# Gated delta-rule layer with a ternary FFN: blocks turned by TensorE instead of by transposing DMAs, and three further edits

**Profiler page.** How to read it: one execution, slowest core, us unless ns; L and a number is a source line. 1 busy time by engine, 2 the same in 40 slices (tenths; PEclk the granted TensorE clock), 3 DMA queues, 4 the chain that set the end, 5 groups by cost and what they waited for, 6 DMA issues and landing times.

```text
span 4953.8 us, 60377 instructions; the slowest of 8 cores (4873.1 to 4953.8 us)
## 1 busy us (share of the span) xinstructions
PE 3791.9 (77%) x20015; PEld 1797.8 (36%) x20015; DVE 1687.4 (34%) x3400; ACT 1595.9 (32%) x3029; POOL 470.8 (10%) x802
## 2 busy tenths in 40 slices
PE   0002638989769979699799979997998899997686
PEld 0001224434324434245344534453444444443232
DVE  1431023236203550156204630464034602560242
ACT  1333222444114430254215421543144405430121
POOL 0870000000000000000000000000000000000000
PEclk9999858999889999899999989999999999998898
DMA  8877944582595547673577358645765465637334
GB/s 167 281 247 186 161 90 119 162 170 103 153 158 170 153 132 161 143 191 103 156 221 189 110 140 221 170 132 137 212 178 138 132 195 178 171 107 186 128 128 119
DMA packets 579970, 792.44 MB, mean 160 GB/s; under 512 B 496470, under 2 KB 496472, under 8 KB 509912
## 3 DMA queue, kind: packets, MB, share of 16 engines
q0 software_dynamic: 76256, 544.84, 36.3%
q1 hardware_dynamic: 503416, 243.74, 23.7%
HBM read 642.27 MB, written 79.17 MB: 146 GB/s over the span
## 4 chain that ended last, share of the span: by engine, by line
PE 51%; DMA 19%; DVE 8%; ACT 6%; DVEq 5%; issue 4%; SPq 3%; another core or an unknown queue 3%; ACTq 2%; POOL 0%; POOLq 0%
PE psD L967 15%; PE psD L1177 11%; PE psD L1266 5%; PE psD L524 5%; PE psD L645 4%; DMA z<-z 4%; DMA fl_tok<-ff 2%; PE psX L1266 2%; PE psY L1266 2%; PE psD L538 2%; DMA k_feat<-k_tok 2%; DVE z L1209 2%; PE psD L1094 2%; DMA v_tok<-ff 2%
## 5 line engine op out<-in xcount | busy, mean ns | idle before, releaser
L1177 PE MATMUL psD<-ring,yqf 128*128 128x512 bf16 x4096 | 942.8, 381 | 63.9 <-DMA yqf<-yq_c 51.6
L1177 PEld LDWEIGHTS psD<-ring,yqf 128*128 128x128 bf16 x4096 | 391.6, 98 | 490.1 <-issue 80.4
L645 PE MATMUL psD<-ff,ring 128*128 128x512 bf16 x2176 | 479.3, 382 | 11.6 <-DMA ring<-s_fir 8.9
L967 PE MATMUL psD<-ff,ring 128*128 128x512 bf16 x2048 | 463.0, 379 | 0.0
L524 PE MATMUL psD<-h,ring 128*128 128x512 bf16 x1536 | 372.5, 387 | 8.2 <-DMA ring<-s_wv 5.9
L977 ACT ACTIVATE hid<-psD,b1b 128x512 bf16<-128x512 f32 x128 | 88.0, 687 | 718.5 <-PE psD L967 718.0
L645 PEld LDWEIGHTS psD<-ff,ring 128*128 128x128 bf16 x2176 | 211.6, 98 | 276.2 <-issue 22.4
L1194 ACT ACTIVATE tslc<-psD,ystat 128x512 bf16<-128x512 f32 x256 | 176.0, 687 | 360.3 <-PE psD L1177 356.1
L967 PEld LDWEIGHTS psD<-ff,ring 128*128 128x128 bf16 x2048 | 200.5, 98 | 242.0 <-issue 0.7
L1209 DVE SCALAR_TENSOR_TENSOR z<-psD,ystat,tslc 128x512 bf16<-128x512 f32 x256 | 191.9, 749 | 223.0 <-PE psD L1177 199.6
L1266 PE MATMUL psD<-ring,yqf 128*128 128x512 bf16 x256 | 102.8, 402 | 210.2 <-DMA z<-z 210.2
(11 more groups left out here) (221 smaller groups left out, 4857.2 us busy)
## 6 DMA issues: line engine op xcount, KB each, us to landing
ring<-s_wf POOLq DMA_DIRECT2D x128, 1024.0 KB, 7.0
ring<-s_fir POOLq DMA_DIRECT2D x72, 1024.0 KB, 6.3
ring<-s_wg POOLq DMA_DIRECT2D x64, 1024.0 KB, 5.5
ring<-s_wu POOLq DMA_DIRECT2D x64, 1024.0 KB, 5.5
ring<-s_wd POOLq DMA_DIRECT2D x64, 1024.0 KB, 5.7
x<-x SPq DMA_DIRECT2D x16, 2048.0 KB, 11.0
ring<-s_cv POOLq DMA_DIRECT2D x24, 1024.0 KB, 5.8
wsl<-w_g SPq DMA_DIRECT2D x8, 2048.0 KB, 35.5
```

The costliest lines, as they stand in the source:

```text
L645: i = e.matmul(ps[b][:, :], chunk(sl, g % 32), ff[:, m * FW + off:m * FW + off + TP], start=(j == j0), stop=(j == j1 - 1))
L967: i = e.matmul(ps[b][:, :], chunk(sl, k), part(k), start=(k == 0), stop=(k == 31))
L1177: i = e.matmul(ps[b][:, :], yqf[it % 2][:, k * 512 + t2 * 128:k * 512 + t2 * 128 + 128], sl[:, k * 512:(k + 1) * 512], start=(k == 0), sto ...
```

**Timings so far.**

- time, three runs: 4996.1, 5262.52, 5289.39 us (median 5262.52)
- the profiled execution: 4955.5 us, span 4953.8 us (cores 4873.1 to 4953.8)
- TensorE matmul (PE) busy: 3791.9 us, 77%, 20015 instructions
- VectorE (DVE), ScalarE (ACT), GpSimd (POOL) busy: 1687.4, 1595.9, 470.8 us
- granted TensorE clock, mean of the slowest core: 0.939
- DMA queue of GpSimd: 544.84 MB, 36.3% of the 16 engines' span
- DMA queue of SyncE, transposes among it: 243.74 MB in 503416 packets, 23.7%

**Computes.**

```python
# x: (16, 2048, 1024); H = 4 heads of 256
h = layernorm(x)
q, k, v = (silu(causal_conv4(h @ W)) for W in (W_q, W_k, W_v))
beta = sigmoid(h @ W_b)
delta = delta_rule(l2norm(q), l2norm(k), v, beta)        # chunks of 32
fs, fl = causal_fir3(v), causal_fir31(v)
hid = gelu(concat(h, fs, fl, delta) @ W_fuse1 + b1)      # 4096 -> 2048
p = floors_and_softmax(hid @ W_fuse2 + b2)               # 4 gates per head
o = rmsnorm(p0 * fs + p1 * fl + p2 * delta + p3 * v)
x = x + o @ W_o
y = act_quant(layernorm(x))                              # round to 127 steps per token
z = silu(y @ ternary(w_gate)) * (y @ ternary(w_up))      # inner 4096
out = x + act_quant(z) @ ternary(w_down)
```

**Patch.** The transposing DMAs are gone. TensorE transposes eight 128x128 blocks into one PSUM bank (`turn`), and VectorE or ScalarE copies them out, or computes from the bank directly (the mix, the squares of q). k is no longer normalised and turned back: the factors of its norm enter the delta rule as `br1` and `br2`. The down projection's first 512 columns go chunk by chunk, with the FIR's second half and the turns of z in between. At the beginning the constants come packed, x is normed and turned first, GpSimd's casts of weights come later (the first tiles read some weights in f32 straight into the ring), the ring starts once two units of the third ternary matrix are done, and the first tile's FIR runs between its delta steps.

```diff
-FEARLY = 5
+FEARLY = 4
+    def turn(e, w, b, blocks, *key):
+        bank_free(w, b)
+        for j, block in enumerate(blocks):
+            i = e.transpose(tb[b][:, j * 128:(j + 1) * 128], block, cst["ident"][:, :])
+        i.then_inc(*s["full" + b].mark(*key))
+    def dve_take(e, w, dst, b, n, *key):
+        w.wait_ge(*s["full" + b].at(*key))
+        e.tensor_copy(dst, turned(b, n)).then_inc(*s["free" + b].mark())
...
+    def ring_direct(it, key, u):
+        return (key in ("q", "k", "v") and it <= 0) or (it == 0 and (key == "o" or (key == "f1" and u % 2 == 1)))
...
-        for i in range(len(casts)):
-            pool_cast(e, w, i)
...
+            else:
+                for g in (16, 17):
+                    w.wait_ge(*s["wq_q"].at(g))
...
-            e.dma_start_transpose(ap(hs[t % 2], c * 128, [[512, 8], [1, 128]]), h_tok[:, c * 1024:(c + 1) * 1024]
-                                  ).then_inc(*s["h_feat"].mark(t, c, slot=c % 2))
+    def pe_h(e, w, t, c):
+        w.wait_ge(*s["h_tok"].at(t, c))
+        src = h_tok if t else h_tok0
+        turn(e, w, h_bank(t, c),
+             [src[:, c * 1024 + k * 128:c * 1024 + k * 128 + 128] for k in range(8)], "h", t, c)
...
+        e.tensor_tensor(br1[:, :], beta_t[:, :], nsd[:, 0:16], ALU.mult)
+        e.drain()
+        e.tensor_tensor(br2[:, :], br1[:, :], nsd[:, 0:16], ALU.mult)
...
     def pe_down(e, w, it):
         for t2 in range(NC):
-            w.wait_ge(*s["zqf"].at(it, t2))
-        for fg in range(2):
...
+            b = DOWN[0][t2]
+            bank_free(w, b)
             for k in range(32):
+                if k % 8 == 0:
+                    emptied(w, XY[k // 8], "z", it, t2, k // 8)
...
+            if t2 == 0 and it + 1 < NT:
+                for c in range(NC):
+                    pe_do(e, w, it + 1, c)
...
+            part = FEARLY * 34
+            if front:
+                pe_fir(e, w, t, 0, part - 34, (part - 1,))
+            for c in range(NC):
+                pe_y(e, w, it, c)
+            if front:
+                pe_fir(e, w, t, part - 34, part, (part - 1,))
+            pe_up(e, w, it, steps)
+            for t2 in range(NC):
+                if front:
+                    m = FEARLY + t2
+                    pe_fir(e, w, t, m * 34, m * 34 + 34, (271,), part // 32)
+                pe_z(e, w, it, t2)
+            pe_down(e, w, it)
```

**Forecast.** TensorE was taken to bound the kernel behind the first few hundred microseconds. 4954 - 290 - 300 + 260 + 40 + 70 = about 4734 us, less 40 to 100 for the front's clock: 4650 us, between 4450 and 4880 eight times in ten.

**Effect.** Run time went down by 6.8%.

The changed kernel takes 0.9325 of the time of the kernel before (95% interval 0.9283 to 0.9367): runs at 4657.8 and 4665.57 us against 4996.1 and 5002.34 us. The other runs of both were disturbed by a lower clock on one die and are left out of the ratio. The prediction said 4650.

The account below looks back on a forecast made before the run.

Parts of the forecast that it names:

- The beginning: First tile's front: its work comes forward and shortens from about 800 to about 500 us, 300 less, 70 given back.
- weights that still bind: First tile's front: 70 us of the 300 us saving given back because the beginning stays bound by weights.
- the clock of the front: Front, 600 to 800 us: the idle clock, low there, returns some 40 to 100 us.
- The reasons given for it: First tile: packed constants, early norm, fewer casts before quantisation and FIR between delta steps bring about 800 to about 500 us.
- Waits for turned blocks: TensorE behind the beginning: its largest waits, for transposed z, turned y and at L945, go; 290 us taken back.
- new waits: Chains through norm, y and z that remain exposed while VectorE and ScalarE gain PSUM copies: 40 us added.
- The turns: TensorE turns 3,328 blocks, each costing half to all of a 256-column product's 0.11 us: 180 to 370 us, 260 taken.
- The sum behind the gate: Tiles after the front: 290 us of waits saved, against 260 us for turns and 40 us for exposed chains.
- The 87.7 us at the gate's small product: TensorE's wait at L945: gelu held up behind the next tile's norm, whose x waits on SyncE behind the FIR transposes.
- The order of the down projection by chunks: Down projection: chunk order, with FIR steps and products between turns, counted within the 290 us taken back.
- the down projection starting after one chunk: Down projection: it starts once one chunk is ready, counted within the 290 us taken back.

**Why the prediction was right, and where its terms were off.**

The main cause of the shorter time is that the first tile reaches its first gate product earlier: 818 us before, 596 after (medians over the cores), 222 of the 255 us by which the median core gained. The tiles behind it bring the rest. Two parts of the change share this. With the old beginning put back and everything else kept, the first gate is at 731 us and the slowest core at 4784.0: so the beginning brings 135 us at the gate and 120 us at the end, and the turns by TensorE, with k no longer turned back, bring the other 87 us of the first tile: the waits for its h and its k turned by DMA, 100.7 and 45.6 us on the slowest core before, are down to one of 45.4 for the norm.

- *The beginning, 300 us less 70 for weights that still bind: 230, and some 40 to 100 more from the clock of the front.* Measured 222 at the first gate for all of it, 50 to 110 less than the two terms together. The clock was not measured by itself: while the first tile's front ran, TensorE was granted 1.00, 0.81, 0.62 and 0.67 from 400 to 800 us before, 0.90 and 0.98 from 400 to 600 us after.
- *The reasons given for it* were mixed. Packed constants were named first; with the strided loads put back alone the kernel took 4660.7 us, with them packed 4663.9. The strided loads hold up SyncE's queue for long only beside the early casts: the first weight load is issued at 9 us in the changed kernel, at 21 with strided loads, at 83 with strided loads and early casts, and with both put back the slowest core takes 4732.7 us. So late casts do without the packing; whether the packing would do without late casts is not shown. The scaling of the first matrix starts at 96 instead of 152 us, yet on the slowest cores all three matrices were done only 22 us earlier (383 against 405 us): from one scaling to the next it took 115 to 117 us instead of 106, and the last matrix took 15 us longer. That the shared transfers set this pace is read from the traces and not shown by a run of its own. And 87 us of the earlier gate are not the beginning's but come with the turns, as said above.
- *Waits for turned blocks, 290 us to be had behind that, less 40 for new waits: 250.* On the slowest core TensorE's idle time from the first gate to the end fell from 550 to 307 us, by 243; the waits for z (210.2), y (51.6) and the stalled gelu (87.7) are nearly all gone, as foreseen, and so is one of 39.2 for the turned o. Both parts were larger than said: waits of 24, 23, 18 and 15 us remain before the turns of z, y, o and before those of the mix, and the delta rule waits 34 us more where VectorE scales a second matrix because k is no longer normalised.
- *The turns, 260 us, from a bracket of 180 to 370.* Too high: TensorE's busy time from the first gate to the end rose by 171 us (3,580 to 3,751). In a full bank the turns start 0.056 us apart, 187 us for 3,328, and doing them all twice made the kernel 119 us longer. The upper end of the bracket had taken a 128-column turn to cost as much as a 256-column product; the lower end, half of it, was the price.
- *The sum behind the gate*: 290 less 260 less 40 would have been a loss of 10. Measured on the slowest core it is a gain of 72 (4,130 to 4,059 us), on the core with the quickest span before one of 13 (4,065 us against a median of 4,052): six of its seven full tiles took 509 to 523 us and one 558, and those after the first on the slowest core of the changed kernel take 516 to 522. So in a tile in which nothing stalls, the turns cost what the waits had cost. What is gained there is the tiles that stalled.
- *The 87.7 us at the gate's small product, read as a norm waiting for x behind the FIR transposes.* Read rightly as far as it went: ScalarE waited 94.9 us in two tiles for that x's statistics. But loading x first in the kernel before made the slowest core 103 us slower (5056.7 us), with the wait moved to the turned h. The step that failed is the place of the cause: as far as the traces show, it is the landing of the transposes, 3 to 11 us in a quick tile and up to 41 in a slow one, not x's place on SyncE's queue. With all of them gone no tile stalls so, and the cores lie 33 us apart instead of 81. Why the landing varies stays open.
- *The order of the down projection by chunks*, counted among the reasons why z's wait goes, is worth nothing: on four chunks at once the slowest core took 4642.7 us. The step behind it, the down projection starting after one chunk, is not what the change does: TensorE turns all four chunks of z before the first product of the down projection.

That the beginning and the waits for turned blocks together outweigh the turns was foreseen, and holds. On the slowest core the measured terms add up: the gate 218 us earlier, 243 us less idle and 171 us more busy time behind it, 290 us in all. Forecast were 270 to 330, 250 and 260. The beginning with its clock was taken 50 to 110 us too high and the turns 90 too dear; these misses ran against each other, and that 4650 lay only 14 us from 4663.9 is luck. The Trainium skill, "VectorE: DVE Perf Modes", section "The three transpose paths", puts a 128x128 bf16 block at 390 ns on TensorE and 1309 ns by DMA; its section "Rules for kernel authors" would choose TensorE where PSUM will do. The direction agrees; for turns in a row the trace has 219 ns as the duration of one and 56 ns from start to start, and the second is the one to sum. "Advanced Engine Details and Errata" of the Trainium skill, section "X-Bar Transpose (TRN2)", says transposing DMAs are as fast as regular ones. This case's trace does not bear that out for small transposes among other transfers: a 2 MB load of x lands in 11 us (median), while one 128x512 transpose needed 3.2 to 41.4.

**What to carry to other kernels.**

Split a long span at the point where the steady work starts before judging a change in it: here most of the gain lay before the first gate, although the largest edit was in the tiles. A transposing DMA that hides behind other work is paid for when its landing varies: look at the spread of the landing times and of the tiles, not at the median. And where a wait ends on a load, ask what that load stood behind, then test by moving it; the queue that serves it can be the cause. Two edits that are put back together and then one alone do not split their sum: here the strided loads hold the first weight load up by 12 us alone and by 74 us beside the early casts.

**What the runs showed that was not expected.**

Turns on TensorE are cheap when they stand in a row. The timeline after (start us, us, count), with eight turns per bank 0.44 to 0.45 us apart at a granted clock of 1.00:

```profile
2640.66 0.61 PE L208 MATMUL psX<-k_ident,z 128*128 128x128 bf16 x8
2641.11 0.61 PE L208 MATMUL psY<-k_ident,z 128*128 128x128 bf16 x8
2641.55 0.61 PE L208 MATMUL psX<-k_ident,z 128*128 128x128 bf16 x8
2642.00 0.61 PE L208 MATMUL psY<-k_ident,z 128*128 128x128 bf16 x8
```

That is 32 blocks in 1.8 us; before, one chunk of z took 6.7 us to land by DMA (median). Emptying a bank comes on top, 0.69 us on VectorE or 1.02 on ScalarE.

The parts of the beginning don't add. With constants and casts put back the third matrix was done at 446 us, with the whole old beginning, which has the same casts and strided loads, at 396 (medians). And the late casts cost something later: the tile after the first gate takes 529 to 538 us on the eight cores of the changed kernel, 518 to 522 with the casts early, and also 518 to 522 with the casts late and the down projection on four chunks at once. So late casts and the order by chunks together cost some 15 us there; of these, 5 on the slowest core are seen as a wait for a ring slot.

The mean granted clock of a core says little here. After an early burst of 32 turns at 30 us TensorE idled, and was granted 0.50 (1.2 GHz) from 100 to 300 us, where the kernel before shows 1.00 (2.4 GHz) in the same idle time; two cores of the changed kernel with spans of 4663.9 and 4662.1 us have means of 0.943 and 0.982.
